# Search tiles every eight slots instead of four, in a hand-ordered loop of 2560 slots; the front's attention a head every 16 slots instead of 17

**Profile.** How to read it: one execution, slowest core, us unless ns; L and a number is a source line. 1 busy time by engine, 2 the same in 40 slices (tenths; PEclk the granted TensorE clock), 3 DMA queues, 4 the chain that set the end, 5 groups by cost and what they waited for, 6 DMA issues and landing times.

```text
span 3191.3 us, 56341 instructions
## 1 busy us (share of the span) xinstructions
PE 3105.1 (97%) x16588; PEld 2015.8 (63%) x16588; DVE 2428.4 (76%) x8690; ACT 1822.4 (57%) x4758; POOL 1103.7 (35%) x2712
## 2 busy tenths in 40 slices
PE   8989999999999999999999999999999999999998
PEld 8867656655666566555666566556655665676666
DVE  4668778777787778777877787778787877687776
ACT  4555565555555555556555555555556555555555
POOL 2234334432343234333433343334332433333331
PEclk9999999999999999999999999999999999999999
DMA  9111101011001000110001010100111001010110
GB/s 219 34 20 22 22 20 19 19 23 20 19 19 23 20 19 19 21 22 10 19 19 25 19 19 19 25 19 19 19 22 20 19 19 21 18 25 17 26 25 18
DMA packets 92763, 81.25 MB, mean 25 GB/s; under 512 B 56542, under 2 KB 87977, under 8 KB 92457
## 3 DMA queue, kind: packets, MB, share of 16 engines
q1 hardware_dynamic: 91505, 77.26, 12.0%
q10 hardware_dynamic: 952, 0.37, 0.1%
HBM read 38.77 MB, written 1.47 MB: 13 GB/s over the span
## 4 chain that ended last, share of the span: by engine, by line
PE 77%; DVE 11%; ACT 5%; issue 4%; POOL 3%; ACTq 0%; DMA 0%; POOLq 0%; DVEq 0%
PE ps L687 44%; PE ps L675 15%; DVE wts L1042 5%; ACT wts L858 2%; PE ps L649 2%; PE ps L585 2%; PE ps L700 2%; PE ps L603 2%; PE ps L634 2%; PE ps L716 2%; PE ps L658 2%; DVE top L1026 1%; ACT L858 1%; PE ps L705 1%; PE ps L594 1%
## 5 line engine op out<-in xcount | busy, mean ns | idle before, releaser
L687 PE MATMUL ps<-wts,table 128*128 128x455 f32 (+1 forms) x5120 | 2204.1, 513 | 0.0
L1042 DVE SCALAR_TENSOR_TENSOR wts<-ps,wts 128x455 f32<-128x455 f32 (+1 forms) x2560 | 1459.6, 579 | 594.5 <-ACT wts L858 578.7
L675 PE MATMUL ps<-st,spread 128*128 128x456 f32 (+1 forms) x2560 | 1353.4, 529 | 62.2 <-DVE wts L1042 57.7
L858 ACT ACTIVATE wts<-ps 128x455 f32<-128x455 f32 (+1 forms) x2560 | 1233.2, 513 | 213.5 <-PE ps L675 208.1
L687 PEld LDWEIGHTS ps<-wts,table 128*128 128x128 f32 x5120 | 942.6, 190 | 172.7 <-issue 96.5
L675 PEld LDWEIGHTS ps<-st,spread 128*128 128x128 f32 x2560 | 483.6, 189 | 517.4 <-DVE wts L1042 392.4
L427 POOL TENSOR_TENSOR cand<-best 114x64 f32<-114x64 f32 (+1 forms) x296 | 86.3, 292 | 1033.8 <-DVE best L1010 1033.0
L833 ACT ACTIVATE cand_e<-top,stat 114x16 f32<-114x16 f32 (+1 forms) x296 | 91.2, 308 | 365.9 <-POOL stat L450 364.9
L829 ACT ACTIVATE sc<-ps 114x128 f32<-114x128 f32 (+1 forms) x296 | 82.0, 277 | 370.1 <-PE ps L649 369.9
L443 POOL TENSOR_SCALAR stat<-top 114x1 f32<-114x1 f32 (+1 forms) x296 | 78.5, 265 | 406.8 <-DVE top L1026 402.0
L848 ACT ACTIVATE st<-ps 128x228 fp32r<-128x228 f32 (+1 forms) x296 | 104.8, 354 | 142.6 <-PE ps L658 141.3
(11 more groups left out here) (141 smaller groups left out, 3385.8 us busy)
## 6 DMA issues: line engine op xcount, KB each, us to landing
st<-st SPq DMA_DIRECT2D x320, 114.0 KB, 3.8
table<-in_table SPq DMA_DIRECT2D x128, 128.0 KB, 6.1
rz_row<-rz_dram SPq DMA_DIRECT2D x56, 228.0 KB, 4.1
rz_row<-rz_dram SPq DMA_DIRECT2D x24, 165.0 KB, 4.1
scratch<-in_x SPq DMA_DIRECT2D x7, 343.0 KB, 4.3
rz_dram<-rz SPq DMA_DIRECT2D x56, 1.8 KB
out<-s SPq DMA_DIRECT2D x7, 113.8 KB
scratch<-in_x SPq DMA_DIRECT2D x3, 245.0 KB, 3.5
```

The source lines that it names most:

```text
L675: mm(ps[0:128, g % NA, 0:t], spread[:, q * 128:(q + 1) * 128], st[:, k % 2, ORDER[c // QUADS], 0:t], start=True, stop=True).then_inc(a_rea ...
L687: mm(ps[0:128, ACC + k % 2, 0:t], table[:, k % H, i, :], wts[:, g % RING, 0:t], start=(c == 0), stop=(c == CH - 1)).then_inc(out_done, 1)
L858: A(wts[:, g % RING, 0:t], ps[0:128, g % NA, 0:t], ACT.Exp).then_inc(e_ready, 1)
L1042: V.scalar_tensor_tensor(out=wts[:, g % RING, 0:t], in0=ps[0:128, g % NA, 0:t], scalar=0.0, in1=wts[:, g % RING, 0:t], op0=ALU.is_ge, op1= ...
```

**Starting point.**

| what | value |
|---|---|
| median of three runs | 3194.76 us (3192.69 to 3196.24) |
| the profiled execution | 3193.13 us |
| its span | 3191.3 us |
| first mask of unit 0 | 133.59 us |
| a pass of seven images (pass 4) | 329.15 us |
| a head of pass 9 (five images, no front) | 28.41 us |
| granted TensorE clock, mean | 0.997 |
| PE, DVE, ACT, POOL busy | 97%, 76%, 57%, 35% |

**Task.**

```
h = h + attention(layernorm(h))
h = h + ffn(layernorm(h))
# ffn, for each of 8 heads and each token:
#   two vectors of 64 scores; the 16 best of each; the 16 best of their 256 sums;
#   softmax over these 16; k and v are the weighted sums of 16 rows of two tables
#   of 4096 rows; then causal attention with q, k, v, and a projection
```

**Patch.** The start of a tile moves from `CH * (k - 1) - 4 + 4 * t` to `CH * (k - 1) - 16 + 8 * t`. Relative to the head before theirs, tiles start at slots -16, -8, 0 and 8 instead of -4, 0, 4 and 8. With three tiles the last one starts at 0 instead of 4. The offsets within a tile are the same. The front's tasks come every 16 slots instead of 17, so the second layer norm begins at q = 192 instead of 199. In the first pass 45 instead of 48 fold groups go early, and the late ones start at q = 211 instead of 219.

```diff
-TILE_START = {CH * (k - 1) - 4 + 4 * t: (k, t) for k in range(HEADS) for t in range(TILES[k // H])}
+TILE_START = {CH * (k - 1) - 16 + 8 * t: (k, t) for k in range(HEADS) for t in range(TILES[k // H])}
...
-PERIOD = 17
+PERIOD = 16
...
-FOLD, FOLD_EARLY, FOLD_LATE = ROWS, 48, 219
+FOLD, FOLD_EARLY, FOLD_LATE = ROWS, 45, 211
```

**Estimate beforehand.** TensorE sets the time, losing some 5% in seven-image passes and 10% in five-image heads to VectorE pile-up and the threshold wait. Terms -7, -12, -38, -5 and +1 give -61: 3134 us, range 3100 to 3195.

**After the run.** Faster: a run takes 1.0% less time than it did.

The kernel after takes 3162.27 us in the median of four runs (3161.62 to 3163.45); the kernel before, run beside it, 3195.23. The ratio is 0.9899 (0.9885 to 0.9912): faster by 33 us, where the forecast was 61. The time lies inside the range; the sign was right and the size about half. The profiled execution took 3162.24 us, its span is 3160.4 (before: 3191.3).

The account below looks back on a forecast made before the run.

Parts of the forecast that it names:

- Seven-image passes: Seven passes of seven images: 5.5 us less each, 2.8 of it in heads 2 to 5; -38 us together.
- VectorE's surplus: Seven-image heads, slots 9 to 12: VectorE's work exceeds TensorE's by 0.9 to 2.0 us; spread, about 0.9, within the 1.1 lead.
- Still covered: Threshold wait with seven images: TensorE reaches the held-up load after 4.1 us against 3.6 needed, so nothing is lost.
- After, the same slots hold 13 steps ... nothing lost: Five-image heads, slots 1 to 12: VectorE 9.5 us against TensorE's 9.5, so the 0.8 lost per head goes.
- No gain there: Threshold wait in five-image heads without a front: 1.3 us lost per head after, 1.4 before.
- With a front ... its loss goes: Five-image heads with a front: 0.6 to 0.9 us of filler covers each threshold window; loss 2.7 to 1.2 a head.
- The start: Start of the program: three fold groups move behind the first layer norm pair, costing +1 us, between -2 and +4.
- rival C: The clock: second layer norm meets other slots; 16 further stretches of 1.7 us at lower clock, 3161 us; chance 0.08.
- that term: Heads 0, 1 and 6 of passes 0 and 8 together: 5 us less.
- A: Rival, slower: threshold wait exposed at every one of 296 tiles; at 0.4 us each 3252 us; chance 0.15.
- B: Rival, no change: period 16's repeated collision costs 0.7 us in some 72 front heads; 3189 to 3200 us; chance 0.08.
- D: Rival, much more: nearly all search loss goes because spreading also shortens the threshold chain; 3085 us; chance 0.07.

Follow-up runs that it names:

- Experiments 2: Kernel after with the front's attention every 17 slots again, so spread tiles and moved folds alone: 3186.96 us, 0.9978 of the kernel before.
- kernel 3: Kernel before with the front's attention every 16 slots instead of 17, nothing else changed: 3185.10 us, 0.9971 of the kernel before.
- the later sum: Edit that moves each tile's partition sum and what hangs on it one slot later; on the kernel after 3129.17 us, on the kernel before 3155.00.
- kernel 8: Kernel before (old tiles, period 17, old folds) with the partition sum and what follows one slot later: 3155.00 us, 0.9879 of the kernel before.
- Kernel 4: Kernel after with the partition sum (offset 14 to 15) and what hangs on it one slot later: 3129.17 us, 0.9796 of the kernel before.
- Kernel 1: Kernel after with the old fold groups (48 early, late ones from 219): 3163.64 us, 0.9902 of the kernel before; first mask at 141.57.
- Kernel 6: Kernel after with head 1's tiles back at slots -4, 0, 4: 3158.60 us, 0.9890 of the kernel before; first mask at 136.75.
- kernel 7: Kernel after with both the later sum and head 1's tiles back at -4, 0, 4: 3124.45 us, 0.9784 of the kernel before; first mask 133.70.
- kernels 9: Kernel 7 with the old starts -4, 0, 4 for all heads of three tiles: 3125.63 us, 0.9781 of the kernel before.
- kernel 12: Kernel 9 with four tiles seven slots apart (-13, -6, 1, 8) instead of eight: 3123.84 us, 0.9775 of the kernel before.
- kernel 5: Kernel after with the three tiles of five-image heads at -12, -4, 4 instead of -16, -8, 0: 3161.32 us, 0.9896 of the kernel before.

**Why the prediction was right, and where it failed.**

*What bounds the kernel: right.* No instruction was added or removed, TensorE's losses alone changed, and the chain's VectorE share fell from 11% to 8%. (One slip had no effect: with three tiles the last one ended at slot 23 before and ends at 19 now, not 27 and 23.)

*Seven-image passes: near in size, 8 us too much in sum, the credit given wrongly.* A pass became 4.5 us shorter instead of the 5.5 forecast. Heads 2 to 5 went from 162.79 to 161.77, and now hold the projection that period 16 brings into head 5 (0.40 for its transposes and 0.91 for L613, in the chain), so their loss fell by 2.3 (forecast 2.8). Heads 0, 1 and 6 gave 3.6, of which 1.3 is that same work moved out of head 6: 2.3 (forecast 2.3). But the prediction had the 2.8 from the spreading, by VectorE's surplus, and gave the period no gain there of its own. Experiments 2 and 3 show the reverse: in heads 2 to 5 spreading alone gives 0.1, the period alone 1.8, and the spreading pays in heads 0 and 1. That the term came out near its size is in this part luck. Head 7 gave nothing (36.57 to 36.72; forecast -0.4), and the step "Still covered" at 4.1 against 3.6 is wrong for it: the later sum takes 0.8 from head 7 and 1.4 from head 6. The lead at those windows must be smaller than the quiet stretch's, which is argued from these two numbers; it was not measured there.

*Five-image heads without a front: the step that failed.* "After, the same slots hold 13 steps ... nothing lost" gave -0.8 a head; measured is +0.8. The other half of that head was right: "No gain there", 1.4 and 1.3 forecast for the threshold, 1.2 measured in both layouts (kernels 8 and 4). The pile-up on VectorE did shrink. Its masks are 6.3% of this head's chain, and were 11.0%, but the head got longer all the same. The mistake was to add up VectorE's work over twelve slots as if its place didn't matter. What I take to be the reason is argued from the waits above and not shown: a late mask also delays what comes after it in three queues, and the pile-up of three near tiles is paid mostly once, while three spread tiles are each met by the next one's run.

*Five-image heads with a front: the second failed step.* "With a front ... its loss goes" gave a loss of 1.2 a head. Head 3 of pass 8 takes 31.20; its work at two front tasks a head is 25.5 + 1.2 + 0.6 + 1.1 = 28.4, a loss of 2.8, what it was. Kernel 4 takes 30.48 there: 0.7 of the threshold wait was still open under the front's filler. The sum also priced pass 0 like pass 8, but pass 0 computes the front of a pass of seven images. By the same pieces (an estimate) the loss in its heads 2 to 5 went from 3.6 a head to 2.8, and in pass 8 from 3.0 to 2.7.

*The start: a missing step*, told above: +5.8 for +1. Kernel 1 showed that the folds didn't do it. Kernel 6 showed that head 1's tiles did 2.7 of it; the other 3.1 are open (kernel 7).

*Heads 1 and the clock: rival C with its sign turned, in part.* Before, head 1 of pass 8 ran at 0.91, and of pass 0 heads 1 and 6 at 0.96 and 0.95; after, all three at 1.00. The row of pass 0's head 1 before:

```profile
165.49:206.47 40.98, 36.30 (x213) 25.06 (x213) 27.29 (x100) 23.88 (x59) 12.25 (x29) 0.96 0.07 17
```

The heads 1 gave 4.1 and 4.6 us. That is most of the -11.0 of that term, which the prediction had at -5, with no term for a better clock or shorter waits in just these two heads: luck, and it covers part of what the five-image heads cost. The clock explains only a part of it. By the mean clocks it took at most 1.6 and 3.6 us (0.04 of 40.98, 0.09 of 39.56), and kernels 9 and 12, with equal tiles and front in pass 8's head 1, ran it at 0.95 and 1.00 in 36.95 and 36.39: 0.6 us apart. Pass 0's head 1 takes 39.80 at 1.00 in kernel 3, with the old tiles, against 40.98 before and 36.83 after, so there the tiles did most. Instead one lower stretch came at head 0 of pass 0 (0.92), right behind the 4.63 us wait at the start.

*Rivals.* A did not come: the wait is exposed at many tiles, but it was so before (kernel 8). B fell: with period 16 the heads repeat one placement and gain by it (kernel 3). D fell too: ScalarE's wait for L450 went only from 364.9 us in all to 311.2. What the threshold costs could be had, but by one slot in its offsets (43.8 us of that wait are left in kernel 4).

**What to carry to other kernels.**

Where several engines run one program of slots in order, look first for an instruction that waits in front of one that doesn't need it: here an offset changed by one slot gave 33 to 39 us, as much as the whole change of layout. When moving work by slots, write down for each moved instruction what stands directly behind it on its engine, at the start of the program too; sums of work over a stretch don't see this. Two changes of one schedule should be tried together as well as alone: both gave 33 us where each alone gave 10 and 7, and only the runs of each alone showed which stretch either one shortens. A task period that divides the head's 32 slots made the heads alike; the tiles' distance need not divide it (kernel 12).

**What was not expected of the hardware.**

The same head (head 1 of pass 8) stood at a mean granted clock of 0.91, 0.96 or 1.00 (between the levels of 1.2 and 2.4 GHz) in the profiles of three kernels that differ only in placement, with 39.56, 38.65 and 34.98 us. Of the 4.6 us between the first and the last, 2.9 are busy time of TensorE (35.85 to 32.96) at equal work. Placement isn't all that decides it. In 29 executions of the kernel before, its mean clock was 0.996 to 0.999; the eight at 0.999 have a median of 3192.8 us, the thirteen at 0.997 and under 3195.5. So with equal placement some lower stretches come in some executions and not in others, and some 3 us of 3195 go with them. Which of the head's waits starts such a stretch was not tried.

```profile
2698.62:2737.27 38.65, 34.44 (x193) 24.04 (x192) 26.31 (x100) 23.69 (x60) 11.81 (x29) 0.96 0.09 18
```

This row is kernel 5's; its neighbours are in the earlier trace rows and above. Distance between tiles had no monotone effect either: with the later sum a head of pass 9 took 27.18, 29.09 and 28.02 us at four, six and eight slots.
